# Mixture-of-experts stage: loads, gathers and the residual moved between two stages, a bias moved to the eviction, one layer norm taken in

## The chip, the core and the metric

One core of a Trainium2 chip runs the whole program. The metric is the device time of one execution in microseconds (us). TensorE (PE, with its weight loads as PEld), VectorE (DVE), ScalarE (ACT), GpSimd (POOL) and SyncE (SP) each run their own instruction stream and meet by semaphores. DMAs are issued by an engine (here SP, POOL, ACT) and move data on their own; each raises a semaphore by 16 when it has landed. The working memory is SBUF, matmul results go to PSUM.

## What is computed

A Perceiver-like stack of two layers on x (32 x 64 tokens of 256 features). The change touches the feed-forward of the first layer, a mixture of 8 experts in which every expert picks its 512 best tokens of 2048:

```python
def _L0_ffn_ref(x, Wr, W1, b1, W2, b2):
    xt = x.reshape(N, D)                                  # N = 2048, D = 256
    scores = softmax(xt @ Wr)                             # E = 8
    G, idx = top_k(scores.T, 512)
    h = gelu(einsum('ekd,edh->ekh', xt[idx], W1) + b1)    # hidden 1024
    X_e = einsum('ekh,ehd->ekd', h, W2) + b2
    return zeros(N, D).at[idx].add(G[..., None] * X_e)
x = x + _L0_ffn_ref(_layernorm(x), ...)
x = x + _L1_xattn_ref(_layernorm(x), ...)                 # next stage
```

## The kernel before, in words

The kernel is a row of stages, each in its own block; between two blocks all engines meet at a barrier and the semaphores are cleared (L63, L64), so work of one stage does not reach into the next. X, the 2048 x 256 residual, stays in SBUF as `main_x` (128 partitions x 16 tiles x 256). The stages around the change, in order:

- `stage_ln` ("ln2"): `bn_stats` of 16 tiles (L83), `bn_aggr` (L86), a square root on ACT (L93) and a reciprocal (L88) give mean and 1/std in `mean_rstd`.
- `stage_moe_route`: 16 times DVE normalises a tile (L1228), SP writes it to DRAM (`moe_xn_scr`, L1157), PE makes logits. Then DVE finds each expert's threshold by a bit search, and per expert e one `one_hot` (L1343, 128 x 2048) and one `table` (L1351 to L1354) write columns `idx_tab[:, e]` and `gate_tab[:, e]`. POOL does nothing there, SP is done after the sixteenth write.
- `stage_moe_experts`: SP zeroes `moe_out_scr` with 16 DMAs (L1400) and then loads per expert W1 and W2 (1 MB each), b1 and b2 into two buffers (L1405 to L1408). POOL gathers the rows of expert e with 4 indirect DMAs (L1418), and scatters the results with 4 indirect DMAs that add into DRAM (L1432). PE runs, per expert: `hidden` (16 matmuls, L1454, each in two passes), `turn` of the next expert's gathered rows (8 transposes, L1444), `rows` (4 chunks of 8 matmuls, L1465, each chunk closed by a one-row matmul with b2, L1466). ACT does the Gelu out of PSUM (L1491). DVE copies the transposed rows (L1502) and evicts the 4 chunks times the gate (L1512); it signals `y_ready` behind the fourth.
- POOL's own order is gather(0), gather(1), scatter(0), gather(2), scatter(1), ...: a gather for expert e+1 stands behind the four scatters of expert e-1. After the last scatter has landed SP loads the whole output (2 MB) into `ex_moe` (L1410), and DVE adds it to X (L1516).
- `stage_ln` ("ln3") repeats the layer norm for the next stage, `stage_feature_major` ("fm3", L1539 to L1560) normalises and transposes X, then the cross attention follows.

Of the kernel before, what the change touches and what calls it, by code (L numbers as in the profile page):

```python
# [1093 lines left out]
def stage_moe_route(nc, X, mean_rstd, consts, a, xn_scr, idx_tab, gate_tab):  # L1094
# [275 lines left out]

def stage_moe_experts(nc, X, consts, a, xn_scr, out_scr, idx_tab, gate_tab):

    with ExitStack() as ctx:
# [20 lines left out]
        block = ctx.enter_context(nc.Block())

        @block.sync
        def _(sp):
            sp.wait_ge(m["zeroed"], 1)
            for i in range(NT):
                sp.dma_start(out_scr[i * P:(i + 1) * P], zero[:]).then_inc(m["zero_out"], 16)  # L1400
            with sp.Fori(0, E // 2) as g:
                for p in range(2):
                    e = g * 2 + p
                    sp.wait_ge(m["y_made"], e + 1)
                    sp.dma_start(w1[:, p], a["L0_ffn_W1"][e].rearrange("(c p) h -> p c h", p=P)).then_inc(w_in[p], 16)  # L1405
                    sp.dma_start(w2[:, p], a["L0_ffn_W2"][e].rearrange("(c p) d -> p c d", p=P)).then_inc(w_in[p], 16)
                    sp.dma_start(b1[:, p], a["ex_b1"][e]).then_inc(w_in[p], 16)
                    sp.dma_start(b2[:, p], a["L0_ffn_b2"][e]).then_inc(w_in[p], 16)  # L1408
            sp.wait_ge(m["scattered"], E * 64)
            sp.dma_start(moe[:], out_scr.rearrange("(i p) d -> p i d", p=P)).then_inc(m["moe_in"], 16)  # L1410

        @block.gpsimd
        def _(pool):
            def gather(k):
                if k > 1:
                    pool.wait_ge(m["xT_made"], k - 1)
                for c in range(SC):
# [4 lines left out]
            gather(0)
            for e in range(E):
                if e + 1 < E:
                    gather(e + 1)
                if e == 0:
                    pool.wait_ge(m["zero_out"], NT * 16)
                pool.wait_ge(m["y_ready"], e + 2)
                if e:
                    pool.wait_ge(m["scattered"], e * 64)  # L1430
                for c in range(SC):
                    pool.indirect_dma_start(out_scr, bass.IndirectOffsetOnAxis(ap=idx_tab[:, e, c:c + 1], axis=0),  # L1432
                                            yg[:, e % 2, c, :], None, compute_op=ALU.add).then_inc(m["scattered"], 16)
# [3 lines left out]
        def _(pe):  # L1437
            def turn(g, p):
                e = g * 2 + p
                pe.wait_ge(x_in[p], g * 64 + 64)  # L1440
# [17 lines left out]
            def rows(g, p):  # L1458
                e = g * 2 + p
                pe.wait_ge(m["y_ready"], e + 1)  # L1460
                pe.wait_ge(m["h_ready"], e * HC + HC + 4)
# [1165 lines left out]
```

## Time and profile before

| | us |
|---|---|
| median of 3 runs | 2144.76 (2140.13 to 2147.29) |
| the profiled execution, its own time | 2133.39 |
| its span, first to last instruction | 2131.6 |
| PE busy / DVE / ACT / POOL in the span | 1534.0 / 1054.0 / 652.6 / 369.3 |
| mean granted TensorE clock | 0.816 of 2.4 GHz |

How to read it: 2131.6 us is the span of one execution. The part between 676 and 1141 us is routing, experts and the third layer norm. The timeline view gives start, duration, engine, source line, operation, output and inputs, and in brackets how long the engine had been idle and what ended that. "x16" is a run of 16 alike. A clock of 1.00 is 2.4 GHz, 0.50 is 1.2 GHz.

### The profile page before, as it was taken

How to read it: one execution, taken by the hardware profiler on the slowest of the kernel's cores; microseconds unless marked ns; L12 is line 12 of the kernel's file. 1: busy time of each engine (PE TensorE's matmuls, PEld its weight loads, DVE VectorE, ACT ScalarE, POOL GpSimd, SP SyncE). 2: the span in 40 equal slices, each digit the busy share in tenths (PEclk: the TensorE clock that was granted, in tenths of full speed). 3: DMA queues.
4: the chain of work that ended last, by engine and by line, in shares of the span. 5: the costliest groups of instructions: out<-in, count | busy, mean ns of one | idle time of the engine just before them, and what ended most of it. 6: DMA issues, size and time to landing. Idle time of an engine off the chain costs nothing. (4 is left out here: it accounts for less than half of the span.)

```text
span 2131.6 us, 34823 instructions
## 1 busy us (share of the span) xinstructions
PE 1534.0 (72%) x13299; PEld 1065.5 (50%) x13303; DVE 1054.0 (49%) x2257; ACT 652.6 (31%) x1318; POOL 369.3 (17%) x490
## 2 busy tenths in 40 slices
PE   5669989898493325999973888884899897496018
PEld 3336757566272323656542666663577676343003
DVE  5458496683804472000004666643445457544971
ACT  2343434434020101121212666651222222224431
POOL 0117052250400001132320332310000000000600
PEclk9868697786675556999995899996999999698559
DMA  9312022122020004242312112213010010000001
GB/s 320 111 30 100 31 70 91 41 91 58 13 100 13 30 0 139 60 118 84 94 20 100 61 62 69 64 43 124 21 40 20 22 41 21 0 0 0 0 0 40
DMA packets 121644, 124.73 MB, mean 59 GB/s; under 512 B 41865, under 2 KB 102673, under 8 KB 120354
## 3 DMA queue, kind: packets, MB, share of 16 engines
q1 hardware_dynamic: 94946, 90.29, 13.9%
q10 hardware_dynamic: 20416, 24.12, 3.3%
q0 software_dynamic: 6144, 8.39, 2.2%
q8 instruction: 97, 1.59, 0.3%
q14 instruction: 41, 0.34, 0.0%
HBM read 82.92 MB, written 31.46 MB: 54 GB/s over the span
## 5 line engine op out<-in xcount | busy, mean ns | idle before, releaser
L1767 ACT ACTIVATE ca_prob<-ca_lg,ca_mn 128x256 f32<-128x256 f32 x256 | 127.9, 501 | 86.0 <-DVE ca_mn L1866 86.0
L2400 POOL TENSOR_SCALAR ff_u<-ff_u 128x2048 f32<-128x2048 f32 x6 | 34.5, 5748 | 586.1 <-ACT ff_u L2373 586.1
L1465 PE MATMUL ex_ps_y<-ex_w,ex_hT 128*128 128x256 f32 x512 | 120.1, 388 | 0.9 <-ACT ex_hT L1491 0.9
L1454 PE MATMUL ex_ps_h<-ex_xiT,ex_w 128*128 128x512 f32 x256 | 114.1, 604 | 8.1 <-DMA ex_b<-in_L_ffn_b_dram 8.1
L1866 DVE CUSTOM_DVE_ANT_0 ca_lg<-ca_ps,ca_amb 128x256 f32<-128x256 f32 x256 | 94.9, 419 | 37.2 <-PE ca_ps L1679 27.1
L1465 PEld LDWEIGHTS ex_ps_y<-ex_w,ex_hT 128*128 128x128 f32 x512 | 95.8, 192 | 21.9 <-issue 9.6
L1688 PE MATMUL ca_ps<-main_consts,ca_prob 128*128 128x128 f32 x512 | 72.2, 285 | 24.7 <-ACT ca_pT L1774 23.9
L1491 ACT ACTIVATE ex_hT<-ex_ps_h,ex_b 128x512 f32<-128x512 f32 x64 | 44.0, 687 | 145.7 <-PE ex_ps_h L1454 145.7
L2337 PE MATMUL ff_ps<-main_xnT,main_ffn_wT 128*128 x192 | 84.1, 601 | 6.1 <-DVE main_xnT L2437 6.1
L2004 PE MATMUL sa_ps<-sa_xu,sa_wq 128*128 128x256 f32 x256 | 64.6, 409 | 32.8 <-DMA sa_wo<-in_sa_OT_dram 14.6
L1432 POOL DMA_INDIRECT moe_out_scr<-ex_yg,moe_idx_tab x32 | 50.4, 1575 | 210.0 <-DVE ex_yg L1512 202.7
L2327 PE MATMUL ff_ps<-main_consts,ff_col 128*1 128x128 f32 x5 | 1.8, 352 | 115.1 <-DVE ff_col L2413 115.1
L1454 PEld LDWEIGHTS ex_ps_h<-ex_xiT,ex_w 128*128 128x128 f32 x256 | 48.8, 193 | 69.6 <-issue 69.6
L1512 DVE TENSOR_SCALAR ex_yg<-ex_ps_y,moe_gate_tab 128x256 f32<-128x256 f32 x32 | 13.3, 478 | 141.9 <-PE ex_ps_y L1466 141.9
L642 PE MATMUL dn_ps<-dn_wv,dn_ctxT 128*128 128x256 f32 x256 | 59.5, 386 | 27.1 <-DVE main_x L1031 27.1
L1418 POOL DMA_INDIRECT ex_xi<-moe_xn_scr,moe_idx_tab x32 | 31.1, 973 | 260.3 <-issue 260.3
L1688 PEld LDWEIGHTS ca_ps<-main_consts,ca_prob 128*128 128x128 f32 x512 | 56.1, 143 | 40.1 <-ACT ca_pT L1774 31.7
L1502 DVE COPY ex_xiT<-ex_ps_x 128x1024 f32<-128x1024 f32 x8 | 9.8, 1225 | 130.9 <-PE ex_ps_x L1444 130.9
L2004 PEld LDWEIGHTS sa_ps<-sa_xu,sa_wq 128*128 128x128 f32 x256 | 51.3, 206 | 43.8 <-issue 18.7
L1539 PE MATMUL fm_ps<-main_consts,fm_xn 128*128 128x128 f32 x96 | 28.5, 439 | 61.6 <-DVE fm_xn L1549 60.7
L642 PEld LDWEIGHTS dn_ps<-dn_wv,dn_ctxT 128*128 128x128 f32 x256 | 49.6, 194 | 41.5 <-issue 35.4
L632 PE MATMUL dn_ps<-dn_ctxT,dn_wk 128*128 128x512 f32 x128 | 66.7, 670 | 4.1 <-ACT dn_kT L744 4.1
(348 smaller groups left out, 3592.8 us busy)
## 6 DMA issues: line engine op xcount, KB each, us to landing
ex_w<-in_L_ffn_W_dram SPq DMA_DIRECT2D x16, 1024.0 KB
xa_ctxT<-in_ctxT_dram SPq DMA_DIRECT2D x32, 256.0 KB, 4.8
xa_ctxN<-in_ctx_dram SPq DMA_DIRECT2D x16, 512.0 KB, 6.1
kT_scr<-dn_kT ACTq DMA_DIRECT2D x16, 512.0 KB, 4.1
v_scr<-dn_v ACTq DMA_DIRECT2D x16, 512.0 KB, 4.8
ca_kT<-kT_scr SPq DMA_DIRECT2D x32, 256.0 KB, 2.9
ca_v<-v_scr SPq DMA_DIRECT2D x32, 256.0 KB, 2.6
sa_vs<-sa_v SPq DMA_DIRECT2D x16, 512.0 KB, 5.5
```

Of the source, the lines that this page charges most:

```text
L632: mm = nc.tensor.matmul(ps[:, 4 + f, :], wk[:, c, f * P:(f + 1) * P], ctxT[:, i % 2, c], start=(c == 0), stop=(c == DC - 1))
L642: mm = nc.tensor.matmul(ps[:, 6 + b, k * D:(k + 1) * D], ctxT[:, i % 2, c, b, k * P:(k + 1) * P], wv[:, c, :], start=(c == 0), stop=(c == ...
L1432: pool.indirect_dma_start(out_scr, bass.IndirectOffsetOnAxis(ap=idx_tab[:, e, c:c + 1], axis=0), yg[:, e % 2, c, :], None, compute_op=ALU. ...
L1454: mm = nc.tensor.matmul(ps_h[:, k % 4, :], w1[:, p, f, k * P:(k + 1) * P], xiT[:, p, f, :], start=(f == 0), stop=(f == DC - 1))
L1465: nc.tensor.matmul(out, hT[:, k, c * P:(c + 1) * P], w2[:, p, k, :], start=(k == 0), stop=False)
L1491: nc.scalar.activation(hT[:, k], ps_h[:, k % 4, :], ACT.Gelu, bias=b1[:, p, k:k + 1]).then_inc(m["h_ready"], 1)
L1688: mm = nc.tensor.transpose(ps[:, bank("pT", n, k), (j * 2 + c) * P:(j * 2 + c + 1) * P], prob[:, n % 2, 2 * k + j, c * P:(c + 1) * P], ident)
L1767: nc.scalar.activation(prob[:, n % 2, j], lg[:, n % 2, j], ACT.Exp, bias=mn[:, n % 2, j:j + 1], scale=-1.0, accum_out=sums[:, n // 2 % 2, ...
L1866: nc.vector.tensor_tensor_reduce(lg[:, n % 2, j], ps[:, j % 4, j // 4 * S2:(j // 4 + 1) * S2], amb[:, n % 2], 1.0, 3e38, ALU.add, ALU.min, ...
L2004: mm = nc.tensor.matmul(bank[:, 0:UT], w[:, c, f * P:(f + 1) * P], xu[:, p, c, :], start=(c == 0), stop=(c == DC - 1))
L2337: mm = nc.tensor.matmul(ps[:, n % 4, :], wT[:, c, n * P:(n + 1) * P], xnT[:, c, bass.ds(g * GT, GT)], start=(c == 0), stop=(c == DC - 1))
L2400: nc.gpsimd.tensor_scalar(u[:, k], u[:, k], -ROUND, None, ALU.add).then_inc(m["u_int"], 1)
```

## The change

- **Routing stage.** Behind the sixteenth row write SP also writes X itself to `moe_out_scr` (in place of zeros in the next stage) and loads weights and biases of experts 0 and 1. POOL gathers for experts 0 and 1 as soon as their columns of the table are there. The buffers for this are allocated outside both stages (`early`).
- **Experts stage.** Nothing is zeroed; the scatters add onto X. The loops over experts are written out. b2 is now loaded to all 128 partitions; DVE multiplies it by the gate (`gb`, 4 small operations per expert) and adds it in the eviction (`scalar_tensor_tensor`). The 32 one-row matmuls are gone. `y_made` and `yg_ready` count halves: DVE evicts and POOL scatters after two chunks of four.
- **The end.** The output is loaded straight into X in four pieces, and `bn_stats`, `bn_aggr`, root and reciprocal of ln3 run in the experts' block, the first on each piece as it lands. ACT takes the square-root table ahead of them. The `stage_ln` "ln3" is gone.

```diff
 # stage_moe_route, sync
+            sp.dma_start(out_scr.rearrange("(i p) d -> p i d", p=P), X[:]).then_inc(x_out, 16)
+            for e in range(2):
+                expert_weights(sp, a, early, e, w_in)
+                sp.dma_start(early["b2"][:, e], a["L0_ffn_b2"][e].partition_broadcast(P)).then_inc(w_in, 16)
...
+            sp.wait_ge(x_out, 16)
+            sp.wait_ge(w_in, 128)
 # stage_moe_route, gpsimd
+            for e in range(2):
+                pool.wait_ge(m["tab_used"], e + 3)
+                for c in range(SC):
+                    pool.indirect_dma_start(early["xi"][:, e, c, :], None, xn_scr.rearrange("i p d -> (i p) d"),
...
 # stage_moe_experts, sync
-            for i in range(NT):
-                sp.dma_start(out_scr[i * P:(i + 1) * P], zero[:]).then_inc(m["zero_out"], 16)
...
+            for e in range(2, E):
+                sp.wait_ge(m["y_made"], (e - 2) * 2 + 2)
+                expert_weights(sp, a, early, e, w_in[e % 2])
+                sp.wait_ge(m["y_ready"], e - 1)
+                sp.dma_start(b2[:, e % 2], a["L0_ffn_b2"][e].partition_broadcast(P)).then_inc(b_in[e % 2], 16)
             sp.wait_ge(m["scattered"], E * 64)
-            sp.dma_start(moe[:], out_scr.rearrange("(i p) d -> p i d", p=P)).then_inc(m["moe_in"], 16)
+            for g in range(NT // CHUNK):
+                sp.dma_start(X[:, g * CHUNK:(g + 1) * CHUNK], out_scr[g * CHUNK * P:(g + 1) * CHUNK * P].rearrange("(i p) d -> p i d", p=P)).then_inc(moe_in[g], 16)
 # gpsimd
+                for j in range(2):
+                    pool.wait_ge(m["yg_ready"], e * 2 + j + 1)
+                    if e and j == 0:
+                        pool.wait_ge(m["scattered"], e * 64)
+                    for c in range(2 * j, 2 * j + 2):
+                        pool.indirect_dma_start(out_scr, bass.IndirectOffsetOnAxis(ap=idx_tab[:, e, c:c + 1], axis=0),
...
 # tensor, rows
-                    mm = nc.tensor.matmul(out, consts[0:1, C_ONES], b2[:, p, :], start=False, stop=True)
-                mm.then_inc(m["y_made"], 1)
+                    if c % 2:
+                        mm.then_inc(m["y_made"], 1)
 # vector
+                for c in range(SC):
+                    nc.vector.tensor_scalar(gb[:, c], b2[:, e % 2], gate_tab[:, e, c:c + 1], None, ALU.mult).then_inc(m["gb_ready"], 1)
...
+                for j in range(2):
+                    dve.wait_ge(m["y_made"], e * 2 + j + 1)
+                    for c in range(2 * j, 2 * j + 2):
+                        ins = nc.vector.scalar_tensor_tensor(out=yg[:, e % 2, c], in0=ps_y[:, c // 2, (c % 2) * D:(c % 2 + 1) * D],
+                                                             scalar=gate_tab[:, e, c:c + 1], in1=gb[:, c], op0=ALU.mult, op1=ALU.add)
...
-            nc.vector.tensor_tensor(X[:], X[:], moe[:], ALU.add)
+            for i in range(NT):
+                if i % CHUNK == 0:
+                    dve.wait_ge(moe_in[i // CHUNK], 16)
+                nc.vector.bn_stats(stats[:, i, :], X[:, i, :]).then_inc(m["stats_made"], 1)
```

SP's stream from the last row write of the routing on, before:

```order
L1157 DMA moe_xn_scr<-rt_xn 128x256
L1154 REGISTER_ALU
L1154 COMPARE_AND_BRANCH
L1099 UNCONDITIONAL_BRANCH
L1396 UNCONDITIONAL_BRANCH
L1400 DMA moe_out_scr<-ex_zero 128x256 x16
L1401 UNCONDITIONAL_BRANCH
```

and in the changed kernel, where L1099 is the end of the routing's block:

```order
L1159 DMA moe_xn_scr<-rt_xn 128x256
L1156 REGISTER_ALU
L1156 COMPARE_AND_BRANCH
L1160 DMA moe_out_scr<-main_x 128x16x256
L1390 DMA moe_w<-in_L_ffn_W_dram 128x2x1024
L1391 DMA moe_w<-in_L_ffn_W_dram 128x8x256
L1392 DMA moe_b<-in_ex_b_dram 128x8
L1163 DMA moe_b<-in_L_ffn_b_dram 128x256
```

These five kinds of DMA now stand ahead of the block's end (the last four of them twice).

POOL's stream in routing and experts, before:

```order
L1366 UNCONDITIONAL_BRANCH
L1099 UNCONDITIONAL_BRANCH
L63 ISA
L1412 UNCONDITIONAL_BRANCH
L1418 DMA ex_xi<-moe_xn_scr,moe_idx_tab 128x256 x8
L1432 DMA moe_out_scr<-ex_yg,moe_idx_tab 2048x256 x4
L1418 DMA ex_xi<-moe_xn_scr,moe_idx_tab 128x256 x4
```

and in the changed kernel:

```order
L1374 UNCONDITIONAL_BRANCH
L1382 DMA moe_xi<-moe_xn_scr,moe_idx_tab 128x256 x8
L1099 UNCONDITIONAL_BRANCH
L63 ISA
L1430 UNCONDITIONAL_BRANCH
L1446 DMA moe_out_scr<-ex_yg,moe_idx_tab 2048x256 x4
L1435 DMA moe_xi<-moe_xn_scr,moe_idx_tab 128x256 x4
```

The first eight gathers have moved across the block's end; the order of the rest is kept, but the four scatters now wait two and two.

## Rows read from the trace of the kernel before

**Rows 1.** Windows: PE, PEld, DVE, ACT, POOL busy (count), PEclk, DMA share, GB/s

```profile
834.00:868.00 34.00, 33.98 (x112) 20.73 (x112) 1.22 (x1) 6.78 (x9) 0.00 (x0) 0.94 0.11 37
...
905.00:939.00 34.00, 31.80 (x113) 19.82 (x112) 2.76 (x6) 6.49 (x9) 10.20 (x8) 1.00 0.35 93
```

**Rows 2.** Timeline, all engines, from the routing's tables to the first expert

```profile
791.99 0.16 DVE L1354 SCALAR_TENSOR_TENSOR moe_idx_tab<-rt_part 128x4 f32 x1
...
811.66 0.16 DVE L1354 SCALAR_TENSOR_TENSOR moe_idx_tab<-rt_part 128x4 uint32<-128x4 f32 x1
...
813.03 0.27 DVE L1495 MEMSET ex_zero<- 128x256 f32 x1 [1.21 <-PEq L64]
...
815.59 1.17 POOL L1418 DMA_INDIRECT ex_xi<-moe_xn_scr,moe_idx_tab  x1 [250.84 <-issue]
...
823.92 1.97 PE L1444 MATMUL ex_ps_x<-main_consts,ex_xi 128*128 128x128 f32 x8 [12.57 <-DMA ex_xi<-moe_xn_scr,moe_idx_tab]
...
825.92 1.23 DVE L1502 COPY ex_xiT<-ex_ps_x 128x1024 f32<-128x1024 f32 x1 [12.62 <-PE ex_ps_x L1444]
...
834.02 16.14 PE L1454 MATMUL ex_ps_h<-ex_xiT,ex_w 128*128 128x512 f32 x32 [8.14 <-DMA ex_b<-in_L_ffn_b_dram]
```

**Rows 3.** Timeline of PE in the experts stage

```profile
850.00 1.04 PE L1444 MATMUL ex_ps_x<-main_consts,ex_xi 128*128 128x128 f32 x8
...
850.94 3.72 PE L1465 MATMUL ex_ps_y<-ex_w,ex_hT 128*128 128x256 f32 x16
...
854.59 0.69 PE L1466 MATMUL ex_ps_y<-ex_b,main_consts 1*128 1x256 f32 x2
...
855.22 3.72 PE L1465 MATMUL ex_ps_y<-ex_w,ex_hT 128*128 128x256 f32 x16
...
884.93 1.09 PE L1444 MATMUL ex_ps_x<-main_consts,ex_xi 128*128 128x128 f32 x8 [2.89 <-DMA ex_xi<-moe_xn_scr,moe_idx_tab]
...
885.85 5.30 PE L1465 MATMUL ex_ps_y<-ex_w,ex_hT 128*128 128x256 f32 x16
...
920.74 1.09 PE L1444 MATMUL ex_ps_x<-main_consts,ex_xi 128*128 128x128 f32 x8 [2.20 <-DMA ex_xi<-moe_xn_scr,moe_idx_tab]
...
1106.77 0.69 PE L1466 MATMUL ex_ps_y<-ex_b,main_consts 1*128 1x256 f32 x2
```

**Rows 4.** Timeline of POOL, scatters of expert 1 and gathers for expert 3

```profile
906.59 1.62 POOL L1432 DMA_INDIRECT moe_out_scr<-ex_yg,moe_idx_tab  x1 [23.63 <-DVE ex_yg L1512]
...
914.11 1.02 POOL L1418 DMA_INDIRECT ex_xi<-moe_xn_scr,moe_idx_tab  x1 [0.30 <-issue]
...
917.97 0.95 POOL L1418 DMA_INDIRECT ex_xi<-moe_xn_scr,moe_idx_tab  x1 [0.30 <-issue]
```

**Rows 5.** Timeline, all engines, from the last expert to the next stage

```profile
1107.51 1.66 DVE L1512 TENSOR_SCALAR ex_yg<-ex_ps_y,moe_gate_tab 128x256 f32<-128x256 f32 x4 [30.28 <-PE ex_ps_y L1466]
...
1115.01 1.55 POOL L1432 DMA_INDIRECT moe_out_scr<-ex_yg,moe_idx_tab  x1 [0.30 <-issue]
...
1118.87 0.38 SPq L1410 DMA_DIRECT2D ex_moe<-moe_out_scr  x1
...
1127.04 4.42 DVE L1516 TENSOR_TENSOR main_x<-main_x,ex_moe 128x4096 f32<-128x4096 f32 x1 [17.87 <-DMA ex_moe<-moe_out_scr]
...
1132.59 5.32 DVE L83 BATCH_NORM_STATS2 ln_stats<-main_x  x16 [0.25 <-issue]
...
1140.98 0.79 DVE L1549 TENSOR_SCALAR fm_xn<-main_x,main_mean_rstd 128x256 f32 x2 [1.23 <-DVEq L1544]
```

**Rows 6.** Timeline of DVE: two operations of one shape, and a one_hot

```profile
167.98 0.40 DVE L399 TENSOR_TENSOR dn_Ti<-dn_Ti,dn_prod 128x228 f32<-128x228 f32 x1
...
181.53 0.71 DVE L399 TENSOR_TENSOR dn_Ti<-dn_Ti,dn_prod 128x228 f32<-128x228 f32 x1
...
806.79 2.29 DVE L1343 TENSOR_TENSOR rt_hot<-rt_iota,rt_row 128x2048 bf16<-128x2048 f32 x1
```

**Rows 7.** Tile ex_w, hidden matmuls: duration ns min/median/max

```profile
L1454 PE MATMUL ex_ps_h<-ex_xiT,ex_w x256: 592/592/1217, 834.0 to 1088.9; 128*128 128x512 f32 x128
```

More of the change, by code:

```diff
@@ L1092, in _, with stage_moe_route @@
                     update(b)
-def stage_moe_route(nc, X, mean_rstd, consts, a, xn_scr, idx_tab, gate_tab):
+def stage_moe_route(nc, X, mean_rstd, consts, a, xn_scr, out_scr, idx_tab, gate_tab, early):
     with ExitStack() as ctx:
@@ L1143, in stage_moe_route @@
         xn_out = [s.sem(f"xn_out{p}") for p in range(2)]
+        x_out, w_in = s.sem("x_out"), s.sem("early_w_in")
+        xi_in = [s.sem(f"xi_in{e}") for e in range(2)]
         NB = 30
@@ L1423, in _ @@
             for e in range(E):
-                if e + 1 < E:
+                if 2 <= e + 1 < E:
                     gather(e + 1)
[L1426 to L1433, printed above, removed]
+                for j in range(2):
[4 more added lines that the diff above has]
+                        pool.indirect_dma_start(out_scr, bass.IndirectOffsetOnAxis(ap=idx_tab[:, e, c:c + 1], axis=0),
+                                                yg[:, e % 2, c, :], None, compute_op=ALU.add).then_inc(m["scattered"], 16)
@@ L1456, in hidden, with rows @@
                     mm.then_inc(m["h_made"], 1)
[L1458 to L1461, printed above, removed]
+            def rows(e):
+                p = e % 2
+                if e:
+                    pe.wait_ge(m["y_ready"], e)
+                pe.wait_ge(m["h_ready"], e * HC + HC)
                 for c in range(SC):
-                    out = ps_y[:, c // 2, (c % 2) * D:(c % 2 + 1) * D]
@@ L1464, in rows @@
                     for k in range(HC):
-                        nc.tensor.matmul(out, hT[:, k, c * P:(c + 1) * P], w2[:, p, k, :], start=(k == 0), stop=False)
-                    mm = nc.tensor.matmul(out, consts[0:1, C_ONES], b2[:, p, :], start=False, stop=True)
-                mm.then_inc(m["y_made"], 1)
-            turn(0, 0)
-            with pe.Fori(0, E // 2 - 1) as g:
-                for p in range(2):
-                    hidden(g, p)
-                    turn(g + p, 1 - p)
-                    rows(g, p)
@@ L1475, in _ @@
-            hidden(E // 2 - 1, 0)
-            turn(E // 2 - 1, 1)
-            rows(E // 2 - 1, 0)
-            hidden(E // 2 - 1, 1)
-            rows(E // 2 - 1, 1)
+                        mm = nc.tensor.matmul(ps_y[:, c // 2, (c % 2) * D:(c % 2 + 1) * D], hT[:, k, c * P:(c + 1) * P], w2[:, p, k, :],
+                                              start=(k == 0), stop=(k == HC - 1))
+                    if c % 2:
+                        mm.then_inc(m["y_made"], 1)
+            turn(0)
+            for e in range(E):
+                hidden(e)
+                if e + 1 < E:
+                    turn(e + 1)
+                rows(e)
@@ L1481, in _ @@
         @block.scalar
         def _(act):
-            act.sem_inc(m["h_ready"], 4)
-            with act.Fori(0, E // 2) as g:
-                for p in range(2):
-                    e = g * 2 + p
-                    act.wait_ge(w_in[p], g * 64 + 64)
-                    act.wait_ge(m["y_made"], e + 2)
-                    for k in range(HC):
-                        act.wait_ge(m["h_made"], e * HC + k + 1)
-                        nc.scalar.activation(hT[:, k], ps_h[:, k % 4, :], ACT.Gelu, bias=b1[:, p, k:k + 1]).then_inc(m["h_ready"], 1)
+            for e in range(E):
+                if e >= 2:
+                    act.wait_ge(w_in[e % 2], e // 2 * 48)
+                if e:
+                    act.wait_ge(m["y_made"], e * 2)
+                for k in range(HC):
+                    act.wait_ge(m["h_made"], e * HC + k + 1)
+                    nc.scalar.activation(hT[:, k], ps_h[:, k % 4, :], ACT.Gelu, bias=b1[:, e % 2, k:k + 1]).then_inc(m["h_ready"], 1)
```

105 lines of the change are left out of this document (58 added, 47 removed).

## The prediction, on record before the changed kernel ran

> **What bounds the kernel now.** I read three views in this order. The windows give busy time and clock by stage, and since every stage ends in a barrier, time saved inside routing, experts or ln3 goes one for one to the end. While the experts run, PE is the bound: 33.98 us busy in a window of 34.00, at a granted clock of 0.94, with DVE at 1.22 and ACT at 6.78 [rows 1]. The timeline then shows where this stage is not bound by PE: before its first matmul, inside it at the transposes, and behind its last. Three gaps follow from it. (1) The table of the last expert is done at 811.82, DVE's first instruction of the next stage comes at 813.03, but PE's first `hidden` matmul starts only at 834.02: PE waits for the gather until 823.92, then DVE copies until 827.15, then the weights are late [rows 2]. (2) From expert 1 on PE waits for a gather ahead of each `turn`: 2.89 and 2.20 us [rows 3], and in the four experts that follow 2.31, 2.23, 2.30 and 2.25 (one row each, the same pattern), 14.18 in sum. (3) From PE's last matmul (1106.77 + 0.69 = 1107.46) to the first instruction of fm3 (1140.98) PE has nothing: 33.52 us of eviction, scatter, load, add and ln3 [rows 3, 5]. I work in the profiled execution's times (2133.39 us, 1.8 more than its span). The median of the runs is 11.4 above it, and I carry the difference over to the median: sum off 2144.8.
>
> **Part 1, loads and gathers ahead.** Removed from the path are the zeroing, the first gathers and the wait for weights. In the changed kernel PE can transpose at once. What is left from the stage's start to `hidden` is the transposes and DVE's copy as they are now, at the same low clock: from 823.92 to 827.15 plus 0.1 for the hand-over, 3.33 us [rows 2]. So `hidden` starts at 813.03 + 3.33 = 816.36 instead of 834.02: **17.7 us** less. What hides the moved work: SP issues nothing in the routing behind its sixteenth row write, so X (2 MB) and 4.3 MB of weights and biases have some 90 us; 2 MB take 8.2 us to land [rows 5]. Nobody in the routing waits behind them but the block's end. POOL can gather from 792.15 on [rows 2]; eight gathers at the pitch of rows 4 ((917.97 - 914.11) / 3 = 1.29) take 10.3, and the last lands 2.8 after its start (920.74 - 917.97) [rows 3, 4], so by 805 to 806 against 811.82. The cover is 6 us; without it the rest comes onto the path.
>
> The cost that the trace doesn't show is the one of gathers beside `one_hot`, a DVE operation of 2.29 us, eight times, with two SBUF inputs [rows 6]. From both sides: nothing, or every gather blocks DVE for its 0.95, 8 x 0.95 = 7.6 us on DVE's path. A gain is excluded, as DVE's work stays the same. Nearest rows: DVE's 128x228 operation takes 0.40 while POOL works on 128x58, and 0.71 while POOL works on 128x234 [rows 6]. So the interference grows with what POOL reads from SBUF, and a gather reads one index per partition. I take 0 and keep 7.6 for the range. The Trainium skill speaks against the move here (SBUF — State Buffer, Who interferes with whom): a VectorE instruction with two SBUF inputs contends with a GpSimd instruction that reads SBUF, and the one that comes second blocks whole. By that rule every meeting costs one side the rest of the other's instruction; it is the first rival below.
>
> **Part 2, b2 in the eviction.** A chunk of `rows` starts at 850.94, its bias matmul at 854.59 and the next chunk at 855.22 [rows 3]: the one-row matmul costs 0.63 us. 31 of them by 0.63 and the last by 0.54 (its 0.69 less what the matmul before it shows beyond its pitch) are **20.1 us**, all on PE, which is the bound. Added on DVE are four 128x256 multiplications per expert and a second input in the eviction. DVE is busy 1.22 of 34 us [rows 1] and has `gb` ready while PE is in `rows` (7.3 us for the first half); if the four took as long as an eviction (1.66 [rows 5]) they are still covered. New wait: SP waits for `y_ready` behind each set of weights, and behind it stands only the next set, which is due 30 us later; DVE waits for b2, issued 25 us before. I cost both at nothing.
>
> **Part 3, scatter by halves.** Now POOL starts the four scatters when four chunks are evicted, and a gather stands behind them: scatter pitch (914.11 - 906.59) / 4 = 1.88 [rows 4]. With halves two scatters are done long before `rows` ends, and the second half needs only half the eviction: the gather is issued 2 x 1.88 + 1.66 / 2 = 4.6 us earlier. The largest wait is 2.89, so all six vanish: 14.2 us, and 6 x 0.16, since the gap is counted from an end that the profile puts 0.16 behind the start of a following operation (834.02 + 16.14 = 850.16 against 850.00 [rows 2, 3]). What is late next is the last Gelu, and expert 0, with no wait at its `turn`, shows it: the transposes start at 850.00 and `rows` at 850.94, without a gap [rows 3]. Expert 1 also shows 5.30 instead of 3.72 for the sixteen matmuls behind its 2.89 wait [rows 3], 1.6 us at the lower clock, which go with the wait. Together **16.8 us**; if only the waits go and the slow stretch stays somewhere, 15.2.
>
> **Part 4, the end.** Step by step from PE's last matmul: half the eviction and the hand-over to POOL 1.15 (1.98 today, to 1109.44, less 0.83); one scatter pitch 1.86, the last scatter to the load's issue 1118.87 - 1115.01 = 3.86; the 2 MB load 8.17 today (to 1127.04), in four pieces by three more issues of 0.4 to 0.5, so 8.2 to 9.7, I take 9.0; the last four of 16 `bn_stats`, 4 x 0.33 = 1.3; then everything from the last `bn_stats` (1137.91) to fm3 (1140.98) as today, 3.07 [rows 5]. Sum 20.3, against 33.5: **13.2 us** (12.5 to 14.0). The addition to X (4.42), one block's end and start, and twelve `bn_stats` are what goes.
>
> Unrolled loops, more semaphores to clear and one square-root table loaded under the tail: no row prices them; by the gaps that loops show now, under 1 us, taken as 0.
>
> **Sum.** 17.7 + 20.1 + 16.8 + 13.2 = 67.8 us: 2133.4 - 67.8 = 2065.6 in a profiled execution, **2077** as a median. Its own range, by the bounds of parts 3 and 4 and the scatter of the runs (2140 to 2147), is 2071 to 2083.
>
> **Rivals.**
> - *The routing gets longer.* Gathers and `one_hot` block each other. If DVE waits: up to 7.6 us, 2085. If POOL waits, only one gather fits between two operations of DVE, they come 2.9 us apart, and eight need 23 us from 792: the last lands near 818, and the barrier waits 6 us, 2083. Rows 6 show that interference exists on this chip's pair of engines (0.71 for 0.40), the small operand speaks against. The time is 2079 to 2086. The rule of the Trainium skill named above is this case.
> - *The waits ahead of `turn` stay.* If the gather's data and not its issue is what is late, for instance because adding DMAs in the queue hold it up, halving moves nothing: 16.8 us come back, 2094; half of it gives 2085. Against it: the last gather is landed and used 2.8 us after its start [rows 3, 4]. This is also the case that halving doesn't do what it says.
> - *More goes than I count.* Denser PE work keeps the clock up from the start of the stage, or the loops cost more than they show: the hidden matmul is 1217 ns at 1.2 GHz and 592 at 2.4 [rows 7], and expert 0 pays some 2 us for its slow start. 2070 to 2073.
> - *Slower than before.* The clock: if the stage, now entered straight from the routing, stayed at 1.2 GHz, an expert of 29.3 us (34.2 less 2.5 and 2.4) would take 29.3 more. From 67.8 / 29.3 = 2.3 experts at the low level on, the kernel is slower than before; three give 2165. For it: expert 1's stretch of 5.30 shows that the clock does fall inside this stage. Against: it fell behind a wait, and the waits go; the first window has 0.94 in spite of its start [rows 1].
>
> **How the numbers follow.** Forecast 0.58, longer routing 0.17, waits that stay wholly or in half 0.10, more than counted 0.09, a rest of small costs between 2083 and 2092 0.04, slower by the clock 0.02. The range goes from 2068 to 2090: it holds the forecast, the longer routing, most of the larger gain and half of the waits. A measurement of this kernel can tell about 0.3% (6.4 us) from no change. All cases but the last lie more than 50 us below 2144.8: faster 0.97, and 0.015 each for the rest of the clock case, of which only 2.2 to 2.5 experts at the low level would fall within 0.3%, and for what I haven't thought of.
>
> **What would show it.** Part 1: the first `hidden` matmul 4.5 us behind the last `idx_tab`, all eight gathers landed before it, `one_hot` still 2.29. Part 2: `hidden` follows directly on `rows`, four chunks in 14.6 instead of 17.1. Part 3: no wait at `turn`, a period of 29.3 per expert. Part 4: 20.3 us from PE's last matmul to fm3. It would be wrong above all if gathers or `one_hot` in the routing are longer than now, if `turn` still waits, or if the four pieces land later than 9.7 us after the first issue.

## The result, and the profile after

Median 2069.63 us of 4 runs (2066.82 to 2072.05) against 2145.40 of the kernel before (4 runs): ratio 0.965, 95% interval 0.9632 to 0.9668. A second measurement, further down, gave 2068.14 against 2140.72, ratio 0.9661 (0.9639 to 0.9682). Forecast: 2077, range 2068 to 2090. All times "from the last table row to fm3" below run from the end of the last write of `moe_idx_tab` to the first `fm_xn`, that is over the head, the eight experts and the end, and nothing else.

| us, profiled executions | before | after | saved | forecast |
|---|---|---|---|---|
| head: last table row to first `hidden` | 22.20 | 7.51 | 14.7 | 17.7 |
| PE from first `hidden` to its last matmul | 273.44 | 232.46 | 41.0 | 36.9 |
| end: PE's last matmul to fm3 | 33.52 | 19.96 | 13.6 | 13.2 |
| sum: last table row to fm3 | 329.16 | 259.93 | 69.2 | 67.8 |

The two profiled executions themselves took 2133.39 and 2072.05 us, 61.3 apart and not 69.2: the changed kernel's ran 6.4 us longer ahead of this stretch and 1.6 behind it, in code that is the same. "The scatter, and the best version" comes back to that.

The windows, one in the first expert and one later (columns as in [rows 1], which they answer to):

```profile
826.00:860.00 34.00, 34.00 (x111) 21.12 (x111) 4.02 (x9) 6.10 (x9) 4.44 (x3) 0.91 0.11 16
897.00:931.00 34.00, 34.00 (x126) 22.36 (x125) 5.49 (x12) 7.13 (x11) 10.20 (x8) 1.00 0.37 98
```

PE is busy throughout in the second one too, where it had 31.80 before. DVE's busy time doubled, 5.49 against 2.76, and PE doesn't wait for it. The head, timeline of all engines (start, us, engine, line, what, idle before), answers to [rows 2]:

```profile
818.03 0.16 DVE L1362 SCALAR_TENSOR_TENSOR moe_idx_tab<-rt_part 128x4 uint32<-128x4 f32 x1
...
822.44 1.94 PE L1460 MATMUL ex_ps_x<-main_consts,moe_xi 128*128 128x128 f32 x8 [4.72 <-PEq L64]
822.47 0.06 DVE L1512 MEMSET ex_eps<- 128x1 f32 x1 [4.28 <-PEq L64]
...
825.70 4.64 PE L1472 MATMUL ex_ps_h<-ex_xiT,moe_w 128*128 128x512 f32 x5 [1.32 <-DVE ex_xiT L1516]
```

Between the start of the stage and `hidden` no load or gather is waited for any more: transposes and `hidden` follow as forecast. But DVE's first instruction comes 4.28 us behind the table's end, where [rows 2] have 1.21. The block of the routing ends late. PE in the experts, answering to [rows 3]:

```profile
842.56 1.04 PE L1460 MATMUL ex_ps_x<-main_consts,moe_xi 128*128 128x128 f32 x8
843.50 14.08 PE L1483 MATMUL ex_ps_y<-moe_w,ex_hT 128*128 128x256 f32 x64
857.42 13.90 PE L1472 MATMUL ex_ps_h<-ex_xiT,moe_w 128*128 128x512 f32 x32
871.15 1.04 PE L1460 MATMUL ex_ps_x<-main_consts,moe_xi 128*128 128x128 f32 x8
...
886.07 13.90 PE L1472 MATMUL ex_ps_h<-ex_xiT,moe_w 128*128 128x512 f32 x32
```

No row ahead of a `turn` has a wait, here or in the five experts that follow. The period is 886.07 - 857.42 = 28.65, and four chunks take 857.42 - 843.50 = 13.92 where they took 17.10. POOL has the gather for expert 2 out early: the first of its four starts at 862.49, right behind the scatters and 8.7 us ahead of its `turn`:

```profile
862.49 1.02 POOL L1435 DMA_INDIRECT moe_xi<-moe_xn_scr,moe_idx_tab  x1 [0.30 <-issue]
```

The end, all engines, answers to [rows 5]:

```profile
1058.20 0.88 DVE L1534 SCALAR_TENSOR_TENSOR ex_yg<-ex_ps_y,moe_gate_tab,ex_gb 128x256 f32<-128x256 f32 x2 [5.93 <-PE ex_ps_y L1483]
...
1061.21 1.55 POOL L1446 DMA_INDIRECT moe_out_scr<-ex_yg,moe_idx_tab  x1 [0.30 <-issue]
1064.97 2.03 SPq L1428 DMA_DIRECT2D main_x<-moe_out_scr  x4
1068.81 2.90 DVE L1543 BATCH_NORM_STATS2 ex_stats<-main_x 128x6 f32<-128x256 f32 x8 [9.73 <-DMA main_x<-moe_out_scr]
1072.14 2.76 DVE L1543 BATCH_NORM_STATS2 ex_stats<-main_x 128x6 f32<-128x256 f32 x8 [0.43 <-DMA main_x<-moe_out_scr]
...
1078.12 0.41 DVE L1581 TENSOR_SCALAR fm_xn<-main_x,main_mean_rstd 128x256 f32 x1 [1.40 <-DVEq L1576]
```

The chain is the one forecast: half an eviction, two scatters, four loads, and `bn_stats` that follow the loads piece by piece. 3.84 us behind the first issue the first rows are in, and the last eight `bn_stats` wait for DMA 0.43 us only.

### The profile page after: what moved, and what is told of

Its sections match the earlier page's. It is cut to its first block and busy times, and to the rows that moved or that the text cites. A ratio compares the mean times of both kernels' runs of the same rounds, so it can differ in the third digit from the quotient of the medians.

```text
span 2070.3 us, 34441 instructions
## 1 busy us (share of the span) xinstructions
PE 1517.4 (73%) x13235; PEld 1064.2 (51%) x13239; DVE 1060.3 (51%) x2287; ACT 650.0 (31%) x1316; POOL 378.8 (18%) x490
## 5 line engine op out<-in xcount | busy, mean ns | idle before, releaser
L1472 PE MATMUL ex_ps_h<-ex_xiT,moe_w 128*128 128x512 f32 x256 | 114.3, 606 | 1.3 <-DVE ex_xiT L1516 1.3
L1483 PE MATMUL ex_ps_y<-moe_w,ex_hT 128*128 128x256 f32 x512 | 112.4, 380 | 0.9 <-ACT ex_hT L1504 0.9
L1483 PEld LDWEIGHTS ex_ps_y<-moe_w,ex_hT 128*128 128x128 f32 x512 | 96.6, 190 | 15.8 <-issue 2.9
L1504 ACT ACTIVATE ex_hT<-ex_ps_h,moe_b 128x512 f32<-128x512 f32 x64 | 44.0, 687 | 176.3 <-PE ex_ps_h L1472 176.3
L1472 PEld LDWEIGHTS ex_ps_h<-ex_xiT,moe_w 128*128 128x128 f32 x256 | 49.6, 194 | 61.4 <-issue 59.3
L399 DVE TENSOR_TENSOR dn_Ti<-dn_Ti,dn_prod 128x150 f32<-128x150 f32 (+15 forms) x144 | 66.6, 462 | 4.9
L2036 PE MATMUL sa_ps<-sa_xu,sa_wk 128*128 128x256 f32 x256 | 62.9, 385 | 7.6 <-ACT sa_k L2117 6.8
L396 DVE TENSOR_TENSOR dn_prod<-dn_Lg,dn_Ti 128x150 f32<-128x150 f32 (+15 forms) x144 | 65.1, 452 | 4.9
L1534 DVE SCALAR_TENSOR_TENSOR ex_yg<-ex_ps_y,moe_gate_tab,ex_gb 128x256 f32<-128x256 f32 x32 | 14.0, 479 | 101.5 <-PE ex_ps_y L1483 101.5
```

The costliest lines, as they stand in the source:

```text
L396: step.done(eng.tensor_tensor(made, Lg[:, slot, j, j + 1:].unsqueeze(1).to_broadcast(shape), Ti[:, slot, c0:last, j:j + 1].to_broadcast(sh ...
L399: step.done(eng.tensor_tensor(rest, rest, made, ALU.subtract))
L1472: mm = nc.tensor.matmul(ps_h[:, k % 4, :], w1[:, p, f, k * P:(k + 1) * P], xiT[:, p, f, :], start=(f == 0), stop=(f == DC - 1))
L1483: mm = nc.tensor.matmul(ps_y[:, c // 2, (c % 2) * D:(c % 2 + 1) * D], hT[:, k, c * P:(c + 1) * P], w2[:, p, k, :], start=(k == 0), stop=(k ...
L2036: mm = nc.tensor.matmul(bank[:, 0:UT], w[:, c, f * P:(f + 1) * P], xu[:, p, c, :], start=(c == 0), stop=(c == DC - 1))
```

## Why the stage starts late: gathers beside one_hot

POOL's timeline in the routing of the changed kernel, and three operations of DVE's beside them:

```profile
799.50 2.43 POOL L1382 DMA_INDIRECT moe_xi<-moe_xn_scr,moe_idx_tab  x1 [230.57 <-DVE moe_idx_tab L1362]
...
807.93 2.79 POOL L1382 DMA_INDIRECT moe_xi<-moe_xn_scr,moe_idx_tab  x1 [0.30 <-issue]
...
816.59 0.95 POOL L1382 DMA_INDIRECT moe_xi<-moe_xn_scr,moe_idx_tab  x1 [0.31 <-issue]
817.84 0.95 POOL L1382 DMA_INDIRECT moe_xi<-moe_xn_scr,moe_idx_tab  x1 [0.30 <-issue]
```

```profile
798.59 2.29 DVE L1351 TENSOR_TENSOR rt_hot<-rt_iota,rt_row 128x2048 bf16<-128x2048 f32 x1
...
807.61 2.29 DVE L1351 TENSOR_TENSOR rt_hot<-rt_iota,rt_row 128x2048 bf16<-128x2048 f32 x1 [0.36 <-issue]
...
813.17 2.29 DVE L1351 TENSOR_TENSOR rt_hot<-rt_iota,rt_row 128x2048 bf16<-128x2048 f32 x1
```

Six of eight gathers take 2.43 to 2.79 us. The last two start behind the end of the last `one_hot` (813.17 + 2.29 = 815.46) and take 0.95. The `one_hot` of 807.61 ends at 809.90 and the gather beside it at 810.72, 0.82 later; the first of all gathers ends at 801.93, 1.05 behind the `one_hot` that started at 798.59: a gather ends only when `one_hot` is over. POOL waits, DVE doesn't (still 2.29). At the forecast's pitch of 1.29 the last gather would have started near 808.5 (799.50 + 7 x 1.29). It starts at 817.84, 0.35 us before the table is done, and the barrier has to wait for it to land. Two experiments took this apart: one takes an operand of `one_hot` out of SBUF, the other leaves the gathers as they are and asks for half of them. A third undoes the early gathers.

**iota in PSUM.** DVE copies the constant once, and `one_hot` reads the copy:

```
+            step.done(nc.vector.tensor_copy(ps_l[:, 0, 0:P], iota[:]))
...
-                nc.vector.tensor_tensor(hot[:, p], iota[:].unsqueeze(1)...
+                nc.vector.tensor_tensor(hot[:, p], ps_l[:, 0, 0:P].unsqueeze(1)...
```

> The changed kernel, but one_hot reads the row of numbers from PSUM instead of SBUF, so that DVE has one SBUF input instead of two. Theory A (gather and one_hot exclude each other by the second SBUF input): the six gathers that took 2.4 to 2.8 us take 0.95 to 1.2, all eight land before the last idx_tab, and the time from it to the first instruction of the experts falls from 4.28 to 1.2 us; 3 us less than the changed kernel, about 2066.5. Theory B (a gather beside any DVE work, or beside weights just loaded, is slow): the gathers stay at 2.4 to 2.8 and the time stays at 2069.6.

Measured: 2061.90 (2059.78 to 2068.11), ratio 0.9636 (0.9612 to 0.9659). POOL, a `one_hot` beside it, then all engines at the stage's start:

```profile
798.80 1.17 POOL L1384 DMA_INDIRECT moe_xi<-moe_xn_scr,moe_idx_tab  x1 [230.33 <-DVE moe_idx_tab L1364]
...
807.80 0.95 POOL L1384 DMA_INDIRECT moe_xi<-moe_xn_scr,moe_idx_tab  x1 [0.30 <-issue]
```

```profile
806.89 2.29 DVE L1353 TENSOR_TENSOR rt_hot<-rt_ps_l,rt_row 128x2048 bf16<-128x2048 f32 x1 [0.37 <-issue]
```

```profile
818.37 0.06 DVE L1514 MEMSET ex_eps<- 128x1 f32 x1 [0.90 <-PEq L64]
...
821.60 2.08 PE L1474 MATMUL ex_ps_h<-ex_xiT,moe_w 128*128 128x512 f32 x2 [1.31 <-DVE ex_xiT L1518]
```

All eight gathers are issued by 808.75, `one_hot` still takes 2.29, the stage starts 0.90 us behind the table and `hidden` 4.13 (forecast 4.5). Beside the one copy nothing else was edited, so `one_hot`'s two inputs in SBUF held the gathers back. Theory B, by which any DVE work or the loaded weights would slow a gather, is refuted. The Trainium skill states the rule (SBUF — State Buffer, Who interferes with whom): a VectorE instruction with two SBUF inputs contends with a GpSimd instruction that reads SBUF, and the one that comes second is blocked for the whole of the other. The trace agrees: each of the six gathers came second and took 2.43 to 2.79 us, and with one operand in PSUM none took more than 1.17.

**One expert gathered early.** Only expert 0's four gathers stay in the routing; expert 1's are issued at the start of the experts (the comments are added here):

```
-            for e in range(2):        # early gathers
+            for e in range(1):
...
+            gather(1)                 # POOL, first in the experts' block
```

> The changed kernel with only expert 0's gather in the routing; expert 1's comes first thing in the experts stage. Theory A (the block's end waits for the eighth gather, which one_hot holds back): the four gathers still take 2.4 to 2.8 us each but are done before the last idx_tab, 4.28 falls to 1.2, and expert 1's gather is hidden under the first hidden matmuls (17 us); 3 us less than the changed kernel, about 2066.5. Rival (the 4.28 us are clearing of semaphores and the longer instruction stream): they stay, 2069.6.

Measured: 2064.86 (2064.69 to 2071.23), ratio 0.9662 (0.9636 to 0.9689). The four gathers are as slow as before (2.43 to 2.79) but over by 807.3, the stage starts 0.92 us behind the table, and expert 1's gather costs no time:

```profile
816.34 0.94 POOL L1436 DMA_INDIRECT moe_xi<-moe_xn_scr,moe_idx_tab  x1 [8.99 <-POOLq L64]
...
818.95 16.86 PE L1474 MATMUL ex_ps_h<-ex_xiT,moe_w 128*128 128x512 f32 x32 [1.32 <-DVE ex_xiT L1518]
```

From the last table row to fm3 it takes 256.6 us, as with iota in PSUM (256.4), against 259.9. So the price of the blocked gathers is 3.4 us, and it arises only when the second set is early too. The rival that the 4.28 us are the barrier's own is refuted by both runs (0.90 and 0.92).

**Gathers late again** (both sets within the experts, the rest as changed):

> The changed kernel with both first gathers back at the start of the experts stage; weights and X stay early. Theory: 4.28 falls to 1.2, and the first transposes start 9.2 us after the stage's start (POOL's lag 2.6, three pitches of 1.29, 2.8 to land), as before the change less what the zeroing held up (10.9 before): 6.1 us more than the changed kernel, about 2075.7. If the zeroing had no part in it, 10.9 and 2077.4. If the early gathers bring nothing, 2069.6.

Measured: 2068.90 (2066.35 to 2071.36), ratio 0.9672 (0.9649 to 0.9696).

```profile
812.96 1.17 POOL L1429 DMA_INDIRECT moe_xi<-moe_xn_scr,moe_idx_tab  x1 [248.10 <-issue]
...
819.75 1.97 PE L1455 MATMUL ex_ps_x<-main_consts,moe_xi 128*128 128x128 f32 x8 [11.09 <-DMA moe_xi<-moe_xn_scr,moe_idx_tab]
...
823.03 2.93 PE L1467 MATMUL ex_ps_h<-ex_xiT,moe_w 128*128 128x512 f32 x3 [1.31 <-DVE ex_xiT L1511]
```

The transposes start 9.3 us behind the stage's start, as expected, and `hidden` 13.9 us behind the table (ended 809.13) instead of 7.5; table to fm3 takes 266.2. The move of the gathers is worth 6.3 us as it was made and 9.8 without the blocking. The timing doesn't show the 6.3 us: 2068.90 against 2069.63, where 2075.7 was expected.

## Parts of the change undone

**Bias as a matmul again** (a one-row matmul closes each chunk; DVE's eviction only multiplies, and the four multiplications for `gb` go):

```
+                    mm = nc.tensor.matmul(ps_y[...], consts[0:1, C_ONES], b2[0:1, p, :], start=False, stop=True)
...
-                        ins = nc.vector.scalar_tensor_tensor(... scalar=gate_tab[...], in1=gb[:, c], op0=ALU.mult, op1=ALU.add)
+                        ins = nc.vector.tensor_scalar(yg[:, e % 2, c], ps_y[...], gate_tab[...], None, ALU.mult)
```

> The changed kernel with b2 back as a one-row matmul behind each chunk and a plain multiplication as eviction. In the changed kernel an expert's four chunks take 13.88 us from start to start, before they took 17.10: 3.22 for four bias matmuls, 0.80 each, where the start-to-start of the bias matmul itself is 0.63. Theory A (the one-row matmul also slows the matmuls around it): 17.1 come back, 25.7 us in sum, about 2095. Theory B (0.63 each is all, the rest came from written-out loops or from DVE's lighter load): 16.4 per expert, 20.1 us, about 2090.

Measured: 2099.55 (2091.96 to 2103.97), ratio 0.9783 (0.9745 to 0.982). PE:

```profile
839.25 3.72 PE L1485 MATMUL ex_ps_y<-moe_w,ex_hT 128*128 128x256 f32 x16
842.90 0.69 PE L1487 MATMUL ex_ps_y<-moe_b,main_consts 1*128 1x256 f32 x2
843.53 3.72 PE L1485 MATMUL ex_ps_y<-moe_w,ex_hT 128*128 128x256 f32 x16
...
856.35 14.00 PE L1472 MATMUL ex_ps_h<-ex_xiT,moe_w 128*128 128x512 f32 x32
...
888.29 14.00 PE L1472 MATMUL ex_ps_h<-ex_xiT,moe_w 128*128 128x512 f32 x32
```

The period is 31.94, 3.29 more than 28.65. A chunk takes 843.53 - 839.25 = 4.28 against 13.92 / 4 = 3.48: the one-row matmul costs 0.80 us, not the 0.63 from its start to the next chunk. The missing 0.17 lies ahead of it: the sixteen matmuls need 3.65 until the bias starts, and 3.48 where another chunk follows. [Rows 3] had the 3.65 (854.59 - 850.94), but no chunk without a bias to hold it against. Theory A is right: the loops are written out here, and a chunk takes the 4.28 of the kernel before (855.22 - 850.94). PE's stretch is 24.9 us longer although expert 0's `hidden` took 0.9 less, 25.8 for 32 bias matmuls. Table to fm3: 284.5, 24.5 more.

**Eviction and scatter as a whole again** (DVE waits for both halves of `y_made`, POOL for both of `yg_ready`):

```
-                    pool.wait_ge(m["yg_ready"], e * 2 + j + 1)
+                    pool.wait_ge(m["yg_ready"], e * 2 + 2)
...
-                    dve.wait_ge(m["y_made"], e * 2 + j + 1)
+                    dve.wait_ge(m["y_made"], e * 2 + 2)
```

> The changed kernel with eviction and scatter behind all four chunks. Theory: the wait ahead of turn comes back in six experts, from the rows of the changed kernel: eviction 1.8, hand-over 0.3, four scatters 7.5, three gather pitches 3.9, 2.8 to land = 16.3 us behind the end of rows against 13.7 of hidden: 2.5 each, 15 in sum; the last expert's scatter ends 4.6 later; 19 to 21 us more than the changed kernel, 2089 to 2091. Rival (the shorter period alone had freed POOL's queue): no wait, 4.6 more, 2074.

Measured: 2093.30 (2087.90 to 2098.27), ratio 0.9753 (0.9721 to 0.9784). PE, and the last eviction and the load's issue from the view of all engines:

```profile
870.02 1.09 PE L1460 MATMUL ex_ps_x<-main_consts,moe_xi 128*128 128x128 f32 x8 [2.54 <-DMA moe_xi<-moe_xn_scr,moe_idx_tab]
...
902.12 15.66 PE L1483 MATMUL ex_ps_y<-moe_w,ex_hT 128*128 128x256 f32 x64
```

```profile
1073.11 1.66 DVE L1534 SCALAR_TENSOR_TENSOR ex_yg<-ex_ps_y,moe_gate_tab,ex_gb 128x256 f32<-128x256 f32 x4 [25.51 <-PE ex_ps_y L1483]
...
1084.42 2.03 SPq L1428 DMA_DIRECT2D main_x<-moe_out_scr  x4
1088.32 2.84 DVE L1543 BATCH_NORM_STATS2 ex_stats<-main_x 128x6 f32<-128x256 f32 x8 [13.55 <-DMA main_x<-moe_out_scr]
1092.89 2.74 DVE L1543 BATCH_NORM_STATS2 ex_stats<-main_x 128x6 f32<-128x256 f32 x8 [1.73 <-DMA main_x<-moe_out_scr]
```

All six waits ahead of `turn` are back, 2.51 to 2.60 us. Behind two of them `rows` takes 15.66 instead of 13.98, as [rows 3] show behind one (5.30 for 3.72). The granted clock was 0.89 in these two stretches and 1.00 in the others, and each cost 1.7 us more. Together PE's stretch is 17.8 us longer, and the end 5.9 (from PE's last matmul to fm3 25.9). Of these 5.9, 4.6 lie ahead of the load's issue (11.45 us behind PE's last matmul, 6.81 in the changed kernel), as expected; the other 1.3 are pieces that landed later (the last eight `bn_stats` wait 1.73 instead of 0.43), and that wait goes up to 1.15 us in runs that leave the end as it is. Table to fm3: 283.7, 23.7 more, where 19 to 21 were expected; the two slow stretches were not in that sum. The rival that the shorter period alone had freed POOL's queue is refuted.

**ln3 apart again** (one load of X and the stage of layer norm behind a barrier; X is still the initial content):

```
-            for g in range(NT // CHUNK):
-                sp.dma_start(X[:, g * CHUNK:(g + 1) * CHUNK], ...).then_inc(moe_in[g], 16)
+            sp.dma_start(X[:], out_scr.rearrange("(i p) d -> p i d", p=P)).then_inc(moe_in[0], 16)
...
+        stage_ln(nc, X, mean_rstd, "ln3")
```

> The changed kernel with one load of 2 MB into X and ln3 as a stage of its own again; X is still the initial content of the output buffer, so no addition. From PE's last matmul to fm3 19.96 us in the changed kernel. Theory: 6.8 to the load, 8.2 for it, 1.1 between the blocks, 5.3 bn_stats, 3.1 to fm3 = 24.5: 4.5 us more, about 2074. Rival (the four pieces cost what the overlap brings): within 1 us of the changed kernel.

Measured: 2077.18 (2071.78 to 2080.85), ratio 0.9679 (0.9645 to 0.9713).

```profile
1063.28 0.38 SPq L1427 DMA_DIRECT2D main_x<-moe_out_scr  x1
1072.84 5.33 DVE L83 BATCH_NORM_STATS2 ln_stats<-main_x  x16 [0.25 <-issue]
...
1081.24 0.79 DVE L1568 TENSOR_SCALAR fm_xn<-main_x,main_mean_rstd 128x256 f32 x2 [1.25 <-DVEq L1563]
```

The end is 24.9 us instead of 20.0 (24.5 expected); table to fm3 264.1, 4.2 more. Merging the layer norm is worth 5 of the 13.6 us of the end, the scatter by halves 4.6. The initial content takes the addition (4.42) away: from the load's issue to ln3's first `bn_stats` it was 1132.59 - 1118.87 = 13.7 us in [rows 5] and is 1072.84 - 1063.28 = 9.6 here, 4.2 less. The three make 13.8 of 13.6. The initial content was not undone by itself, so its 4.2 is read across two kernels.

**Weights late again** (the first two experts' weights and biases issued in the experts' block; gathers stay early), run twice since the first timings lay 17 us apart:

```
-            for e in range(2, E):
-                sp.wait_ge(m["y_made"], (e - 2) * 2 + 2)
+            for e in range(E):
+                if e >= 2:
+                    sp.wait_ge(m["y_made"], (e - 2) * 2 + 2)
                 expert_weights(sp, a, early, e, w_in[e % 2])
```

> The changed kernel with weights and biases of experts 0 and 1 loaded at the start of the experts stage; X's write and the first gathers stay in the routing. Theory: expert 0's 2 MB land 8.2 us after their issue if expert 1's do not slow them, 11.5 if they share as before the change; first hidden matmul 9 to 12 us behind the stage's start instead of 3.2: 6 to 9 us more than the changed kernel, 2075.5 to 2078.5. If early weights bring nothing, 2069.6.

> The changed kernel with the first two experts' weights issued within the experts' stage again, as before the change: the same kernel as the run of late weights, whose four timings lay 17 us apart (2064.5 to 2081.8) and could not show a difference of 5. Its trace showed hidden(0) starting 12.3 us after the last table row instead of 7.5. If the stage's length carries through, this kernel is 4 to 6 us slower than the changed kernel of the same job (ratio to before higher by 0.002 to 0.003); if something gives it back later, the two are within 2 us.

Measured: 2069.90 (2064.54 to 2081.83), ratio 0.9644 (0.9613 to 0.9674), then 2078.25 (2062.12 to 2080.54), ratio 0.9698 (0.9668 to 0.9729), beside 2068.14 of the changed kernel on the same chip. The first:

```profile
829.54 16.48 PE L1469 MATMUL ex_ps_h<-ex_xiT,moe_w 128*128 128x512 f32 x32 [6.18 <-DMA moe_b<-in_ex_b_dram]
```

`hidden` starts 12.3 and 12.1 us behind the table instead of 7.5; table to fm3 264.6 and 264.3, 4.4 to 4.7 more. That is less than the 6 to 9 expected: `hidden` came 8.1 us behind the stage's start (821.46), not 9 to 12. The first timing (no difference) contradicts its trace, the second (10 us) goes beyond it; both lie within what the next section shows.

## The scatter, and the best version

> The kernel before, once more, as a control. Between the two profiled executions the parts of the program outside routing, experts and ln3 differ by 6.4 us ahead of them and 1.6 us behind them, in code that is the same. Theory (scatter of executions): a second profile of the kernel before shows differences of the same size, 2 to 8 us, outside these stages, and within 0.5 us from the last idx_tab to the first fm3 instruction (329.2 us). Rival (the change slows the stages ahead of and behind it): this profile agrees with the first within 1 us everywhere.

> The changed kernel again, unedited, on one chip with the two kernels below. It should come within 3 us of its first median (2069.6). Its stage from the last table row to the feature-major copy should again take 259.9 us, since nothing there depends on chance. Two theories on the rest: (1) the cross attention that follows is longer than in the kernel before by a fixed effect of the change: then it takes 315 us again (before: 310.0, its control 310.2); (2) its length goes with the granted clock of that execution: then it may be anywhere from 310 to 323, and over the runs of one kernel the time falls as the clock rises.

> The changed kernel with one_hot's iota operand in PSUM, again, as the candidate for the best version. In the stage it saves 3.4 us (last table row to the first hidden matmul 4.1 instead of 7.5, less some clock). Beside the changed kernel of the same job it should be 3 to 7 us faster (ratio to before lower by 0.0015 to 0.003). If the first job's 7 us were scatter, the two are within 2 us.

The kernel before again, unedited: 2139.99, ratio 1.0003 (0.9984 to 1.0022), table to fm3 328.4. Its two traces differ by 3.1 us ahead of this stretch, 2.8 behind it and 0.8 in it (0.5 was expected); those of the changed kernel by 6.7 ahead of it. So the 6.4 us by which the changed kernel's first trace was longer ahead are scatter as well. The changed kernel again: 2068.14 (2060.40 to 2078.53); 259.6. iota in PSUM again: 2067.69 (2063.11 to 2073.87), ratio 0.966 (0.9637 to 0.9684), 257.3: 0.5 us faster than the changed kernel beside it and not 3 to 7, so most of the first 7 us were scatter. The stage repeats within 1 us, the program doesn't. These are the windows of the cross attention that follows, fm3 to the next `fm_xn`, of the kernel before, the changed kernel, and the changed kernel again (columns as in [rows 1]):

```profile
1140.98:1450.98 310.00, 238.91 (x2612) 190.82 (x2612) 177.45 (x724) 186.82 (x627) 84.91 (x144) 0.89 0.19 62
```

```profile
1078.12:1393.42 315.30, 245.51 (x2612) 194.98 (x2612) 177.54 (x724) 187.55 (x627) 85.08 (x144) 0.88 0.19 61
```

```profile
1071.10:1401.79 330.69, 260.10 (x2612) 205.66 (x2612) 177.49 (x725) 188.21 (x627) 84.87 (x144) 0.85 0.19 58
```

The same 2612 matmuls, DVE and ACT as busy as ever, but PE 238.9, 245.5 and 260.1 us at a granted clock of 0.89, 0.88 and 0.85. Two runs of one kernel differ by 15 us in that stage, so a fixed 315 is refuted and the length goes with the clock, with a wider reach than the 310 to 323 expected. But all eleven traces of kernels with the change have more (314.0 to 330.7) than the two of before (310.0 and 310.2), which points to something that the change adds there. What it is stays open. Over the ten runs of the changed kernel the mean clock goes with the time: 0.814 gave 2072.1 and 2078.5, 0.817 to 0.819 gave 2065.9 to 2069.8, 0.821 gave 2060.4.

| kernel | table to fm3, us | median, us | ratio to before |
|---|---|---|---|
| changed | 259.9, 259.6 | 2069.63, 2068.14 | 0.9650, 0.9661 |
| iota in PSUM | 256.4, 257.3 | 2061.90, 2067.69 | 0.9636, 0.9660 |
| one expert gathered early | 256.6 | 2064.86 | 0.9662 |
| gathers late | 266.2 | 2068.90 | 0.9672 |
| weights late | 264.6, 264.3 | 2069.90, 2078.25 | 0.9644, 0.9698 |
| ln3 apart | 264.1 | 2077.18 | 0.9679 |
| whole scatter | 283.7 | 2093.30 | 0.9753 |
| bias as a matmul | 284.5 | 2099.55 | 0.9783 |

iota in PSUM is 2.3 to 3.5 us better by its traces, and one expert gathered early 3.4: these two can't be told apart. Timed, iota's ten runs have a median of 2065.6 and the changed kernel's ten 2068.6, which agrees but is within the noise: by timing neither is shown to be faster than the changed kernel.

## Why the prediction was right, and where it wasn't

The time fell into the range, 7.4 us under the forecast; the mechanism was right in three parts of four. That these 7.4 are few is in part luck, as "The sum" shows.

- **Part 1, the head: missed by 3.0 us.** The step that failed is "I take 0" for gathers beside `one_hot`. The first rival happened, in its form in which POOL waits: one gather per operation of DVE, 2.9 us apart. The prediction had named longer gathers as a sign of being wrong. The blocking costs 3.4 us; the stage also starts 0.3 sooner without it (0.90) than in [rows 2] (1.21). The rival had priced 6 us at the barrier, which comes 3.1 later: it counted eight pitches up to the last start, where there are seven, and the last two gathers find `one_hot` over. How rows 6 misled: I read DVE's 0.40 and 0.71 against the width of POOL's operand. These are POOL's rows beside them, and before them an operation of DVE's with POOL idle, from timelines of the kernel before:

```profile
163.23 0.33 DVE L399 TENSOR_TENSOR dn_Ti<-dn_Ti,dn_prod 128x168 f32<-128x168 f32 x1
```

```profile
167.69 0.40 POOL L396 TENSOR_TENSOR dn_prod<-dn_Lg,dn_Ti 128x58 f32<-128x58 f32 x1
```

```profile
181.32 0.67 POOL L399 TENSOR_TENSOR dn_Ti<-dn_Ti,dn_prod 128x234 f32<-128x234 f32 x1
```

  With POOL idle DVE's operation takes 0.19 us at 30 columns and 0.33 at 168, which makes 0.39 at 228 (an estimate by the slope). So the 0.40 is no interference at all: POOL's operation ended at 168.09, 0.11 behind DVE's start. In the second pair it ended at 181.99, 0.46 behind DVE's start, and DVE's ended at 182.24, 0.25 later. The lost time is what was left of the partner, and only through its duration does the partner's size come in. Laid side by side by start and end, the rows fit exclusion, and would have made that rival the likelier case.
- **Part 2, the bias: right, mis-sized.** The term "the one-row matmul costs 0.63 us" was 0.80: 32 x 0.80 = 25.7 instead of 20.1, and four chunks took 13.92 where 14.6 was forecast. The four multiplications of DVE are hidden (1.13 us per expert), as is the new wait of SP's.
- **Part 3, scatter by halves: right.** No wait at any `turn`. By difference it gave 41.0 - 25.7 + 0.9 = 16.2, forecast 16.8. The 0.9 is expert 0: from `hidden` to the next `turn` 16.86 us against 15.98, at a granted clock of 0.82 against 0.86. That is scatter too: the other kernels with the change took 15.9 to 16.9.
- **Part 4, the end: right**, 13.6 for 13.2. The four pieces took from 1064.97 to the last `bn_stats` 9.9, where 9.0 + 1.3 had been priced.
- **The sum.** 67.8 - 3.0 + 5.6 - 0.9 - 0.6 + 0.4 = 69.3, measured 69.2: two errors of opposite sign. Since part 3 was taken by difference, this sum tests nothing by itself. The way from it to the median had two more terms. The profiled execution came out at 2072.05 instead of 2065.6: 1.4 less in the stage, 8.0 more outside it. And "the median is 11.4 above it" was carried over, but that gap belongs to one execution: this time the median was 2.4 below. 6.5 - 13.8 gives the 7.4 under the forecast (but for rounding). Neither term comes from the working of the change; both are of the size by which executions of one kernel differ. The timed difference is 75.8 and 72.6; with intervals of about 4 us the 3 to 7 us beyond 69.2 are no part of the change that a trace shows.
- **The rivals.** "More goes than counted" met the median (2070) by the chance terms above: the stage gave 1.4 us more than forecast, not 4 to 7. Its reason did not happen either: the surplus is the bias, and expert 0 was not faster. "The waits stay" and "slower by the clock" did not happen: in the second window the clock is 1.00.

## What to carry to other kernels

Before work of GpSimd (indirect DMAs too) is moved beside VectorE operations with two SBUF inputs, lay overlapping rows of both engines side by side by their ends, with a row of the operation undisturbed; if one loses just what is left of the other, expect exclusion. Here one operand in PSUM avoided it, and so did moving only as much as fitted. The price of a small instruction on the engine that bounds is the difference of two pitches, with and without it; its own start to the next start leaves out what it costs the one ahead. A change worth 0.2% is to be read from the stage's length in the trace, which repeats within 1 us here, not from medians, which differed by 8 us between two measurements of the same edit (weights late).

## What the runs showed of the hardware that was not expected

- A gather that finds a 2.29 us `one_hot` with two SBUF inputs under way ends 0.8 to 1.1 us behind it; with one operand in PSUM it takes 0.94 to 1.17 beside it too, and `one_hot` costs 2.29 in both cases.
- A one-row matmul of 256 columns costs 0.63 us to the next start and 0.17 us ahead of it.
- A wait on PE is followed by a stretch at a lower clock sometimes only. With the whole scatter it was behind two of six waits of 2.51 to 2.60 us (clock 0.89 over 15.5 us, 1.7 us lost each). In both traces of the kernel before it was behind the longest (2.89 and 2.82) and behind none of the other ten (2.15 to 2.36).
- The same cross attention ran in 315.3 and 330.7 us with the same code, at granted clocks of 0.88 and 0.85. What decides the clock there was not found.
